# A hand-drawn memory map for a two-layer kernel, with the second layer's first work placed in the first layer's last steps and norms applied tile by tile on ScalarE

### Which function is being tuned?

```python
def _layernorm(x, axis=-1, eps=1e-05):
    m = jnp.mean(x, axis=axis, keepdims=True)
    v = jnp.var(x, axis=axis, keepdims=True)
    return (x - m) / jnp.sqrt(v + eps)
...
# layer 0, attention: x (4, 256, 512), 32 query heads of 16, one shared key and value head
    q = (hidden_states @ Wq).reshape(b, s, NUM_HEADS, HEAD_DIM)
    kv = hidden_states @ Wkv
    k, v = (kv[..., :HEAD_DIM], kv[..., HEAD_DIM:])
    scores = jnp.einsum('bqhd,bkd->bhqk', q, k) * scale
...
    scores = jnp.where(causal[None, None], scores + bias[None], -jnp.inf)
    attn = jax.nn.softmax(scores, axis=-1)
    out = jnp.einsum('bhqk,bkd->bqhd', attn, v).reshape(b, s, h)
    return out @ Wo
...
# layer 0, linear layer with 16 adapters of rank 16
    out = jnp.einsum('bsd,od->bso', x, W) + bias
    xa = jnp.einsum('bsd,erd->ebsr', x, A)
    w = coeffs * scales
    upd = jnp.einsum('ebsr,eor,e->bso', xa, Bf, w)
    return out + upd
...
# layer 1, attention: 32 query heads of 128 in 8 groups, with rotated q and k
    q = q * cos + _rotate_half(q) * sin
    k = k * cos + _rotate_half(k) * sin
    qg = q.reshape(B, NUM_KV_HEADS, G, T, HEAD_DIM)
    scores = jnp.einsum('bkgtd,bksd->bkgts', qg, k) * scale
    scores = jnp.where(causal, scores, -jnp.inf)
    attn = jax.nn.softmax(scores, axis=-1)
    out = jnp.einsum('bkgts,bksd->bkgtd', attn, v)
...
    return jnp.einsum('bto,ho->bth', out, Wo)
...
# layer 1, gated layer, F = 1376
    up = xt @ W_up.T
    gate = jax.nn.silu(xt @ W_gate.T)
    y = gate * up @ W_down.T
...
    x = x + _layernorm(_L0_attn_ref(_layernorm(x, axis=-1), ...), axis=-1)
    x = x + _layernorm(_L0_ffn_ref(_layernorm(x, axis=-1), ...), axis=-1)
    x = x + _layernorm(_L1_attn_ref(_layernorm(x, axis=-1), ...), axis=-1)
    x = x + _layernorm(_L1_ffn_ref(_layernorm(x, axis=-1), ...), axis=-1)
```

### What does the change do?

The tiles get fixed addresses from a map that `memory` draws, so that the second layer's first weights, its XT and its tables have places that are free while layer 0 still runs. Their loads are issued from batches 1 to 3 of layer 0. The splits of the weights, the norms and turns of batches 0 and 1, the k, v and half of the q projection of the first step, and a half of the output projection of one tile run in the last 27 steps of layer 0. What was the tail is spread over the attention's first two steps. The second layer's norms become TileNorm: one tile each, with a shift from GpSimd, and applied by ScalarE instead of VectorE; the sums of the last layer are GpSimd's but for three tiles. `acc` is copied to rather than zeroed and added to for the first three batches.

```diff
-    def dve_a2(dve, b, t):
-        ln2.apply(dve, b * BT + t, y[:, t, :], y[:, t, :])
     def dve_n3(dve, b, t):
-        if finishing(b):
-            dve.wait_ge(x1_done, b * BT + t + 1)
-        else:
-            dve.wait_ge(x1_last, t + 1)
+        dve.wait_ge(x1_done, b * BT + t + 1)
         ln3.stats(dve, b * BT + t, xrow(b, t))
-    def dve_a3(dve, b, t):
-        if b:
-            dve.wait_ge(x1T_done, (b - 1) * BT + t + 1)
-        ln3.apply(dve, b * BT + t, xrow(b, t), x1_tok[:, t, :])
...
+        if b == NB and s == 6:
+            last_wo(pe, 0, 0)
+        ahead["tensor"](pe, b, s)
...
-class BatchNorm:
-    def __init__(self, name, sb, sem):
...
-    def inverse(self, pool, use, minus_half):
-        pool.wait_ge(self.var_ready, use + 1)
-        pool.tensor_tensor(self.rstd[:, use % 2, :], self.var_eps[:, use % 2, :], minus_half[:, 0:BT], ALU.pow)\
-            .then_inc(self.rstd_ready, 1)
-    def apply(self, dve, use, source, target):
-        n = use % 2
-        dve.wait_ge(self.rstd_ready, use + 1)
-        for t in range(BT):
-            dve.tensor_scalar(target(t), source(t), self.mv[:, n, t, 0:1], self.rstd[:, n, t:t + 1],
-                              ALU.subtract, ALU.mult).then_inc(self.normed, 1)
...
 class Stream:
-    def __init__(self, sb, sem, X, XT, acc, ps, ident, minus_half, x2_done, x2_last):
-        self.x2_done, self.x2_last = x2_done, x2_last
+    def __init__(self, keep, sb, sem, X, XT, acc, ps, ident, minus_half, x2_done):
+        self.x2_done = x2_done
         self.X, self.XT, self.acc, self.ps, self.ident, self.minus_half = X, XT, acc, ps, ident, minus_half
-        self.post = BatchNorm("post", sb, sem)
-        self.pre = BatchNorm("pre", sb, sem)
+        self.post = TileNorm("post", keep, sem)
+        self.pre = TileNorm("pre", keep, sem)
         self.tok = sb("turn_tok", [P, 2 * BT, D], F32)
         self.summed = sem("summed")
         self.last_summed = sem("last_summed")
         self.hi_out = sem("turn_hi_out")
         self.lo_out = sem("turn_lo_out")
-    def rows(self, what, b):
-        return lambda t: what[:, b * BT + t, :]
-    def post_moments(self, dve, rnd, b):
-        self.post.moments(dve, rnd * NB + b, self.rows(self.acc, b))
-    def post_apply(self, dve, rnd, b):
-        self.post.apply(dve, rnd * NB + b, self.rows(self.acc, b), self.rows(self.acc, b))
-    def add(self, engine, rnd, b):
+    def post_moments(self, dve, rnd, n):
+        self.post.stats(dve, rnd * NT + n, self.acc[:, n, :])
+        self.post.moments(dve, rnd * NT + n)
+    def post_inverse(self, pool, rnd, n):
+        self.post.inverse(pool, rnd * NT + n, self.minus_half)
+    def post_apply(self, act, rnd, n):
+        self.post.apply_act(act, rnd * NT + n, self.acc[:, n, :], self.acc[:, n, :])
+    def add(self, engine, rnd, n):
         X, acc = self.X, self.acc
-        for t in range(BT):
-            n = b * BT + t
-            engine.wait_ge(self.post.normed, rnd * NT + n + 1)
-            done = self.last_summed if rnd == 1 and b == NB - 1 else self.summed
-            engine.tensor_tensor(X[:, n, :], X[:, n, :], acc[:, n, :], ALU.add).then_inc(done, 1)
-    def pre_moments(self, dve, rnd, b):
+        engine.wait_ge(self.post.normed, rnd * NT + n + 1)
+        done = self.last_summed if rnd == 1 and n >= LAST_SUMS else self.summed
+        engine.tensor_tensor(X[:, n, :], X[:, n, :], acc[:, n, :], ALU.add).then_inc(done, 1)
+    def pre_stats(self, dve, rnd, n):
         if rnd:
-            dve.wait_ge(self.summed, b * BT + BT)
-        elif b == NB - 1:
-            dve.wait_ge(self.x2_last, BT)
+            dve.wait_ge(self.summed, n + 1)
         else:
-            dve.wait_ge(self.x2_done, b * BT + BT)
-        self.pre.moments(dve, rnd * NB + b, self.rows(self.X, b))
-    def pre_apply(self, dve, rnd, b):
-        self.pre.apply(dve, rnd * NB + b, self.rows(self.X, b), lambda t: self.tok[:, b % 2 * BT + t, :])
+            dve.wait_ge(self.x2_done, n + 1)
+        self.pre.stats(dve, rnd * NT + n, self.X[:, n, :])
+    def pre_moments(self, dve, rnd, n):
+        self.pre_stats(dve, rnd, n)
+        self.pre.moments(dve, rnd * NT + n)
+    def pre_inverse(self, pool, rnd, n):
+        self.pre.inverse(pool, rnd * NT + n, self.minus_half)
+    def pre_apply(self, act, rnd, n):
+        if rnd * NT + n >= 2 * BT:
+            act.wait_ge(self.turned, rnd * NT + n - 2 * BT + 1)
+        self.pre.apply_act(act, rnd * NT + n, self.X[:, n, :], self.tok[:, n % (2 * BT), :])
...
+    def w_part(g, c0, c1, k0, k1):
+        return w_raw[:, k0:k1, c0:c1], dram["w1"][g][:, k0:k1, c0:c1]
+    def sync_ahead(sp, b, s):
+        if b == 1 and s in (6, 7):
+            k0 = 2 * (s - 6)
+            sp.dma_start(*w_part(0, 0, QC, k0, k0 + 2)).then_inc(kvw_in, 16)
+        if (b, s) in ((1, 8), (1, 9), (2, 6), (2, 7)):
+            n = ((1, 8), (1, 9), (2, 6), (2, 7)).index((b, s))
+            sp.dma_start(*w_part(0, QC, GW, n, n + 1)).then_inc(qw_in, 16)
+        if b == 2 and s in (8, 9, 10):
+            table, name = ((cos, "cos"), (sin, "sin"), (causal, "causal"))[s - 8]
+            sp.dma_start(table[:, :], dram[name]).then_inc(tables_in, 16)
+        if b == NB - 1 and s in (6, 8, 10, 12):
+            if s == 6:
+                sp.wait_ge(l0["q_done"], NB * KD)
+            n = (s - 6) // 2
+            sp.dma_start(wo_raw[:, n, :], dram["wo1"][0][:, n, :]).then_inc(wo_in, 16)
...
+    def first(g, b):
+        return isinstance(g, int) and g == 0 and b == 0
+    def second(g, b):
+        return isinstance(g, int) and g == 0 and b == 1
+    def tensor_ahead(pe, b, s):
+        if b == NB - 1 and s in (5, 9, 14, 15):
+            n = (5, 9, 14, 15).index(s)
+            if n < BT:
+                pe.wait_ge(l0["ffn_out"], BT + n + 1)
+            else:
+                pe.wait_ge(l0["wo_out"], BT + n + 1)
+            stream.turn(pe, 0, n, 6 + n % 2)
+        if b == NB and s == 2:
+            pe.wait_ge(l0["masked"], 2 * l0["heads"])
+            pe.wait_ge(stream.lo_out, BT)
+            pe.wait_ge(early_lo, 1)
+            pe.wait_ge(kvw_lo, 1)
+            project_kv(pe, 0, 0)
+        if b == NB and s == 8:
+            pe.wait_ge(early_lo, 2)
+            pe.wait_ge(qw_lo, 1)
+            project_q(pe, 0, 0, 0)
     def tensor(pe):
+        pe.wait_ge(early_lo, 3)
+        pe.wait_ge(qw_lo, 2)
+        project_q(pe, 0, 0, 1)
         tail["pe_wo"](pe)
-        for t in range(2 * BT):
-            stream.turn(pe, 0, t, FIRST_BANKS[t])
-        pe.wait_ge(stream.lo_out, BT)
-        pe.wait_ge(kvw_lo, 1)
-        project_kv(pe, 0, 0)
-        tail["pe_x1T"](pe)
-        for t in range(2 * BT, NT - BT):
-            stream.turn(pe, 0, t, FIRST_BANKS[t])
-        pe.wait_ge(qw_lo, 2)
-        pe.wait_ge(stream.lo_out, 2 * BT)
-        project_q(pe, 0, 0, 0)
-        project_q(pe, 0, 0, 1)
-        tail["pe_ffn"](pe)
+        pe.wait_ge(l0["oT_out"], 2 * NB * KD)
         turn_v(pe, 0, 0)
...
+    def scalar_ahead(act, b, s):
+        if b == NB - 1 and s in (6, 10, 15):
+            n = (6, 10, 15).index(s)
+            stream.hi(act, 0, n, 6 + n % 2)
+        if b == NB and s == 0:
+            stream.hi(act, 0, 3, 7)
+        if b == NB and s == 3:
+            act_kv(act, 0, 0)
+        if b == NB and s == 5:
+            act_k_hi(act, 0, 0)
+    def scalar_late(act, b, s):
+        if b == NB - 1 and s in (2, 3):
+            act_kvw(act, 0, 2 * (s - 2), 2 * (s - 1))
+        if b == NB - 1 and s in (7, 11):
+            n = (s - 7) // 4
+            act_qw(act, 0, 0, 2 * n, 2 * n + 2)
+        if b == NB and s in (1, 2):
+            act_qw(act, 0, 1, 2 * (s - 1), 2 * s)
+        if b == NB - 1 and s in (4, 8, 12, 14):
+            stream.pre_apply(act, 0, (4, 8, 12, 14).index(s))
     def scalar(act):
-        tail["act_wo_out"](act)
-        act_kvw(act, 0)
-        for t in range(2 * BT):
-            stream.hi(act, 0, t, FIRST_BANKS[t])
-        act_qw(act, 0, 0)
-        act_qw(act, 0, 1)
-        tail["act_x1T"](act)
-        for t in range(2 * BT, NT - BT):
-            stream.hi(act, 0, t, FIRST_BANKS[t])
-        act_kv(act, 0, 0)
-        act_k_hi(act, 0, 0)
         act_q(act, 0, 0, 0)
         act_q_hi(act, 0, 0, 0)
         act_q(act, 0, 0, 1)
+        tail["act_wo_out"](act, 0)
         act_q_hi(act, 0, 0, 1)
-        tail["act_ffn_out"](act)
+        tail["act_wo_out"](act, 1)
...
+    def vector_ahead(dve, b, s):
+        if b == NB - 1 and s in (6, 10, 15):
+            n = (6, 10, 15).index(s)
+            stream.lo(dve, 0, n, 6 + n % 2)
+        if b == NB and s == 0:
+            stream.lo(dve, 0, 3, 7)
+        if b == NB and s == 4:
+            dve_k_cos(dve, 0, 0)
+        if b == NB and s == 5:
+            dve_k_add(dve, 0, 0)
+        if b == NB and s == 6:
+            dve_k_lo(dve, 0, 0)
+    def stats_ahead(dve, b, s):
+        if b == NB - 1 and s in (3, 7, 11, 13):
+            n = (3, 7, 11, 13).index(s)
```

(180 more changed lines are left out.)

376 lines of the change are left out of this document (183 added, 193 removed).

### What does the profiler show before the change?

The page is one execution under the profiler, slowest core; times in us unless marked ns, Lnnn a source line. Parts: engine busy times, 40 slices in busy tenths (PEclk is TensorE's granted clock), DMA queues, the critical chain, the costliest instruction groups (busy, mean ns, idle before and its releaser), DMA issues.

```text
span 1198.1 us, 22841 instructions
## 1 busy us (share of the span) xinstructions
PE 1080.1 (90%) x7400; PEld 936.2 (78%) x7400; DVE 739.8 (62%) x2271; ACT 616.9 (51%) x1463; POOL 621.0 (52%) x720
## 2 busy tenths in 40 slices
PE   4678897786799999999999999999999978999995
PEld 3356675555689998989989999999989856888884
DVE  3778787757666666565566656565665775433446
ACT  3468776743556665656666565666666531111110
POOL 1589798854535344534544454453445424544444
PEclk9799999987899999999999999999999988999998
DMA  7111212021001011001101110010100100111101
GB/s 256 59 62 42 64 47 62 2 102 53 36 2 54 1 37 54 35 0 53 35 0 53 35 47 6 35 53 0 35 0 2 53 1 27 53 54 53 53 1 70
DMA packets 36920, 50.38 MB, mean 42 GB/s; under 512 B 4835, under 2 KB 26225, under 8 KB 35827
## 3 DMA queue, kind: packets, MB, share of 16 engines
q1 hardware_dynamic: 36240, 49.27, 12.2%
q10 hardware_dynamic: 614, 0.29, 0.1%
HBM read 44.10 MB, written 5.24 MB: 41 GB/s over the span
## 4 chain that ended last, share of the span: by engine, by line
PE 61%; DVE 8%; ACT 4%; issue 4%; POOL 1%; DVEq 0%; ACTq 0%; POOLq 0%
PE bank L177 20%; PE bank L178 19%; PE bank L179 19%; PE bank L1455 2%; ACT prob L1624 1%; DVE q_sum L1725 1%; DVE q_sum L1720 1%; ACT q_rot L1591 1%; ACT q_rot L1590 1%; DVE pT_lo L1756 1%; DVE turn_tok L1243 1%; DVE post_six L1225 1%; DVE XT_lo L1313 1%; DVE pre_six L1225 1%; DVE acc L1243 0%
## 5 line engine op out<-in xcount | busy, mean ns | idle before, releaser
L177 PE MATMUL bank<-XT_hi,w_hi 128*128 128x256 f32 x768 | 221.6, 288 | 3.8 <-DVE XT_lo L1313 3.8
L178 PE MATMUL bank<-XT_lo,w_hi 128*128 128x256 f32 x768 | 218.3, 284 | 0.0
L179 PE MATMUL bank<-XT_hi,w_lo 128*128 128x256 f32 x768 | 218.1, 284 | 0.0
L177 PEld LDWEIGHTS bank<-XT_hi,w_hi 128*128 128x128 f32 x768 | 147.1, 192 | 4.0 <-DVE XT_lo L1313 4.0
L1624 ACT ACTIVATE prob<-prob,neg_max 128x128 f32<-128x128 f32 (+1 forms) x256 | 113.3, 444 | 67.6 <-DVE neg_max L1744 67.6
L179 PEld LDWEIGHTS bank<-XT_hi,w_lo 128*128 128x128 f32 x768 | 146.7, 191 | 0.0
L178 PEld LDWEIGHTS bank<-XT_lo,w_hi 128*128 128x128 f32 x768 | 146.7, 191 | 0.0
L1901 POOL TENSOR_SCALAR prob<-prob,row_inv 128x128 f32<-128x128 f32 (+1 forms) x256 | 137.3, 554 | 4.9 <-DVE row_inv L1752 4.9
L1893 POOL TENSOR_TENSOR q_rot<-q_rot,sin 128x512 f32<-128x512 f32 x64 | 82.3, 1287 | 86.7 <-ACT q_rot L1591 86.7
L1889 POOL TENSOR_TENSOR k_rot<-k_rot,sin 128x256 f32<-128x256 f32 x32 | 23.6, 738 | 177.0 <-ACT k_rot L1591 177.0
L425 POOL TENSOR_TENSOR prob_lo<-prob,prob_hi 128x768 f16<-128x768 f32 x64 | 105.1, 1645 | 15.9 <-ACT prob_hi L576 15.9
(11 more groups left out here) (195 smaller groups left out, 3219.0 us busy)
## 6 DMA issues: line engine op xcount, KB each, us to landing
wo_raw<-in_wo_dram SPq DMA_DIRECT2D x9, 1024.0 KB, 4.8
ffn_raw<-in_ffn_w_dram SPq DMA_DIRECT2D x11, 768.0 KB, 4.3
w_raw<-in_w_dram SPq DMA_DIRECT2D x8, 1024.0 KB, 6.2
q_aug<-q_bounce SPq DMA_DIRECT2D x112, 64.0 KB, 2.1
w_raw<-in_w_dram SPq DMA_DIRECT2D x8, 512.0 KB, 4.2
q_bounce<-q_stage SPq DMA_DIRECT2D x16, 192.0 KB, 2.0
X<-in_x_dram SPq DMA_DIRECT2D x4, 512.0 KB, 9.1
out_dram<-X SPq DMA_DIRECT2D x8, 256.0 KB, 2.0
```

The lines of the kernel that those rows point to most:

```text
L177: pe.matmul(out, lh, rh, start=first, stop=False)
L178: pe.matmul(out, lh, rl, start=False, stop=False)
L179: return pe.matmul(out, ll, rh, start=False, stop=last)
```

### What were the times without the change?

| | us |
|---|---|
| median of 3 runs (lowest, highest) | 1199.25 (1197.17, 1200.18) |
| the profiled execution | 1199.91 |
| its span | 1198.1 |
| TensorE busy in the span | 1080.1 (90%) |
| VectorE busy | 739.8 (62%) |
| ScalarE busy | 616.9 (51%) |
| GpSimd busy | 621.0 (52%) |

### Faster or slower?

The edit cost 0.76% of the run time.

The changed kernel took 1208.8 us (median of 4 runs, 1208.7 to 1209.6) against 1198.9 us: a ratio of 1.0076, 95% interval 1.0056 to 1.0096, 9.9 us slower. Its profiled execution took 1208.8 us and has a span of 1207.0 us, at a mean granted clock of 0.956.

The account below looks back on a forecast made before the run. TensorE was taken to set the pace over most of the run, but VectorE to be the busy engine at 260 to 290 us, where the change acts. Gains of 12 + 4 + 3 = 19 us gave 1180 us, range 1169 to 1193.

Parts of the forecast that it names:

- The norms' term: End of the attention and kernel end: ScalarE applying norms tile by tile saves 4 us at the end, 3 us of TensorE idling.
- The move's gain: Between the layers: second layer's first work moved into layer 0's last steps, first scores at about 275 instead of 301 us.
- 6 us for slower last steps of the first layer: Last layer-0 steps: GpSimd's three weight splits, 2.4 us each, with slower last steps cost 6 us more.
- the 8 us for the turns and the linear layer: First attention steps of the second layer: turns and linear layer of layer 0's last tiles move in, costing about 8 us.
- the net 12 us forecast: Change between the layers: 26 us gained, less about 8 us and 6 us in costs, put at 12 us net.
- The way to the other side: Last layer-0 steps stretched 15 us on GpSimd, tail norms stalling TensorE another 12 us: about 1207 us; slower had chance 0.07.

### Why was the prediction wrong?

**The main cause of the result.** The forecast was 1180 us, 19 us faster; the kernel took 1208.8 us, 9.9 us slower. It became slower because the norms at the end of the second layer's attention, and the last norms, are applied by ScalarE tile by tile, with a shift on GpSimd. With these norms batched on VectorE again and all moved work left in place, the kernel took 1195.3 us instead of 1208.8. With the new norms alone put into the kernel before, it took 1205.0 instead of 1199.4 us. Every profiled run with the new norms needs 181.8 to 184.3 us from step 26 of the second layer's 32 attention steps to the second activation of the gated layer (its second gate); the three without (before, batched on VectorE, tile by tile on VectorE) need 176.3 to 177.2.

The two medians give the norms 13.5 us and 5.6 us. In the traces they cost 9.7 us in the changed kernel and 8.9 us alone, in that stretch and behind the last matmul; what the medians have above and below that isn't explained.

Part of the stretch's loss goes through TensorE's clock. The two runs with the new norms whose mean granted clock there was 0.95, as in the three without them, took 181.8 and 182.0 us; the three at 0.93 to 0.94 took 183.5 to 184.3 us. So 5.3 to 5.5 us are lost even at the clock of the kernel before, and some 2 us come with the lower one. In the changed kernel TensorE idled 20.3 us of the stretch instead of 15.3.

**The norms' term had the wrong sign.** The forecast took 4 us off the end and 3 us off the idle time around the end of the attention, because VectorE is busy there: four applications took 4.0 us in the last 8. Measured were +2.2 and +7.5 us, a miss of 16.7 us. The forecast also read the end wrongly: in the kernel before the last matmul ends at 1185.6 us, not 1184.2, and the span 12.5 us later, not 14. Three things stand against the argument:

- VectorE was busy but ScalarE was on the chain. In the last steps TensorE waits for probabilities, which come from ScalarE's exponentials over VectorE's reciprocal and GpSimd's multiplication. In the last step two applications put 1.5 us in front of the second half of the exponentials, and the second half started 3.9 instead of 2.6 us behind the last of the first. Behind that step the applications for the last four tiles stand ahead of the gated layer's first gate in ScalarE's order, and TensorE waited 4.4 us there for a turned tile instead of 1.9. The trace shows these two delays; no run took them apart. An engine that is 5 to 6 tenths busy still has no free place in a fixed order where its next instruction is the one that others wait for.
- One application costs more on ScalarE. It takes 0.80 to 0.82 us, two in a row 1.51; on VectorE one took 0.54 us and two in a row 1.00 where GpSimd left it alone. The Trainium skill, "ScalarE: Activation LUTs", section "What ACT_TABLE_LOAD costs", gives 186 ns and 0.833 ns an element for an activation and about 93 ns more for each pointer operand, of which an application has two; by that, 512 elements are about 0.80 us as an estimate. The trace agrees. The Trainium skill, "VectorE: DVE Perf Modes", section "Mode 2×_2P — use both read ports for one tensor", says that a single-source operation from SBUF reaches twice the rate in float32 too. By that rule the application was a job for VectorE, and the trace agrees in direction: 0.54 us for an application, 0.69 us for a sum of the same size. The 4.0 us that the forecast wanted to save were not four of these: the first two applications took 1.00 us together, and the last two 2.88 us, as GpSimd was summing beside them.
- GpSimd got more to do in one queue. At the end each of the eight tiles needs a power and a shift from it (0.55 and 0.27 us), and five a sum of 1.27 us, where the kernel before had four powers and six sums. Its first sum starts at 1192.3 us, though ScalarE had applied that tile's norm by 1186.2, and stores that go out in order wait for its last sum at 1202.5 us. So the place of the sums in that queue counts here too.

**Which part of the norms it was.** Tile-wise norms on VectorE, without the shift and with the sums in their old places, took 1199.9 us: 8.9 us of the 13.5 come back. The engine, the shift and the sums' places were put back together, so their shares aren't told apart. Cutting into tiles costs 1.5 us in the traces of the two stretches; by the medians it could be up to 4.6 us, of which the rest isn't explained.

**The move's gain: the mechanism was right, the size was not.** The forecast had the second layer's first scores 26 us earlier and charged 6 us for slower last steps of the first layer; the first exponential of the second layer's attention came 20.8 us earlier, which is that difference (20 us). How closely it fits is partly luck: with the same code ahead of it, that mark stood at 297.3 us in another run without the move and at 303.8 in the kernel before, and at 277.4 to 284.3 us in five runs with it. The last steps do end later: the first layer's last exponential starts at 250.3 to 257.4 us in the six profiled runs with moved work, at 245.6 and 250.0 us in the two without. The term that failed was the 8 us for the turns and the linear layer inside the first attention steps: the first two steps grew by 18.6 us, from 48.6 to 67.2, and took 67.1 to 68.4 us in every profiled run that had the whole tail spread over them. Of the net 12 us forecast, 2.2 were there at the third step.

**Why it was 18.6 and not 8.** The 8 us stood for the turns and the linear layer alone, and the first layer's tail (the last norms, sums, turns and linear layer of its last two tiles) is a chain that goes from engine to engine. Leaving it out of the first attention step made the kernel 14.0 us faster and that step 11.1 us shorter. Moving it in front of the attention in one block didn't help: 1211.0 us, with a single wait of 9.8 us for the normed tile. So the chain's length had only found a new place. In the changed kernel TensorE also ran at a granted clock of 0.78 from 301 to 320 us, where it waited 7.2 us for a normed tile. In the second step something else stands in the way, by the trace alone and not tried: GpSimd's split of the output weights takes 4.6 us and now runs between the tail's last linear layer and its norm:

```profile
320.91 4.62 POOL L1985 TENSOR_TENSOR wo_lo<-wo_raw,wo_hi 128x2048 fp32r<-128x2048 f32 x1 [19.12 <-ACT wo_hi L1633]
325.48 0.55 POOL L176 TENSOR_TENSOR ln_rstd<-ln_var_eps,minus_half 128x1 f32<-128x1 f32 x1
```

**The way to the other side.** The forecast gave slower a chance of 0.07, by stalls of 12 us in the first steps and 15 us of longer first-layer steps, for 1207 us. The time came within 2 us of that by luck, for another reason: the first layer's last exponential came 6.0 us later and not 15, and the stalls only ate the gain. That the new norms could lose time at all was not among the ways considered.

### What carries over to other kernels?

Before work is moved off a busy engine, look at what the receiving engine does at that very place: if its next instruction is on the chain (here the exponentials), the moved work delays the chain by nearly its own length (1.5 us of applications put the second half of the exponentials 1.3 us later). Price a chain over several engines that is moved into new steps by its length, not by its matmuls; leaving it out once shows what it costs. When a change has two parts in one diff, run each alone: here all but these norms is a gain of 0.25% (95% interval 0.06% to 0.45%) that the norms hid.

### What was not expected of the hardware?

- The same program spreads by about 1%: 23 runs of the kernel before on one chip took 1191.8 to 1204.4 us, with mean granted clocks from 0.968 down to 0.957, lower as a rule where the run was slower. A single profile can't settle 5 us; stretches between marks within the profiles could.
- With the norms alone put into the kernel before, the gated layer's matmuls started 0.227 us apart on the mean in its one profile; in the seven other profiles it was 0.231 to 0.232 us, all at a granted clock of 1.00. That run's tiles lie at other addresses, but no run here tests whether that is the reason.
- Next to GpSimd's sums the same application on VectorE took 1.47 and 1.48 us instead of 0.54. In the kernel before, the last four applications take 4.01 us: the first two 1.00 us, beside a single small power of GpSimd, and the last two 2.88 us, while GpSimd made two sums from 1191.45 to 1194.11 us:

```profile
1190.38 1.00 DVE L1243 TENSOR_SCALAR acc<-acc,post_mv,post_rstd 128x512 f32<-128x512 f32 x2
1191.52 2.88 DVE L1243 TENSOR_SCALAR acc<-acc,post_mv,post_rstd 128x512 f32<-128x512 f32 x2
```
